# Edge pass of a graph attention layer: a batch's work laid over three steps of the loop, with doubled one-hot tiles

### What does this kernel compute?

```python
def _L0_gnn_ref(feat, src, dst, W, attn_l, attn_r):       # feat = layernorm(x)
    ft = (feat @ W).reshape(n, H, D)                      # 8 heads of 32
    a1 = jnp.einsum('nhd,hd->nh', ft, attn_l)
    a2 = jnp.einsum('nhd,hd->nh', ft, attn_r)
    e = jax.nn.leaky_relu(a1[src] + a2[dst], negative_slope=ALPHA)
    m = jax.ops.segment_max(e, dst, num_segments=n)
    ex = jnp.exp(e - m[dst])
    s = jax.ops.segment_sum(ex, dst, num_segments=n)
    alpha = ex / s[dst]
    msg = ft[src] * alpha[:, :, None]
    out = jax.ops.segment_sum(msg, dst, num_segments=n)
    return jax.nn.elu(out.reshape(n, H * D))
...
x = x + _L0_gnn_ref(_layernorm(x, axis=-1), src, dst, L0_gnn_W, L0_gnn_attn_l, L0_gnn_attn_r)
```

### What does the change do?

The loop's step now holds work of more batches at a time. TensorE begins a step with the sums of batch b, then looks up batch b+1, folds, counts and brings batch b+2, and spreads batch b+3. Before, it began a step with the bringing of batch b and ended it with that same batch's sums. VectorE and ScalarE are reordered to match. `src_hot` and `cell_hot` have two buffers each, and their waits go back two batches. One of the two exponentials, the copy in PSUM, is gone. The masks are split into parts with semaphores of their own. The counts of batch b+2 are stored after a wait for their last part. GpSimd's code is the same, but the bringing that it waits for comes a step sooner in TensorE's order.

```diff
     def quarter(self, k):
-        return self.q * (4 * NBT) + self.i * 4 + k + OPEN + 1
+        return self.q * (4 * NBT) + self.i * 4 + k + 2 * UNITS + 1
...
-    with eng.Fori(0, BODIES) as k:
+    with eng.Fori(0, BODIES - 1) as k:
         for u in range(BUF):
-            step(*[Batch(q, k, u + n) for n in range(4)])
-    for u in range(TAIL):
-        step(*[Batch(q, BODIES, u + n) if u + n < TAIL else None for n in range(4)])
+            step(*[Batch(q, k, u + n) for n in range(6)])
+    for u in range(BUF + TAIL):
+        step(*[Batch(q, BODIES - 1, u + n) if u + n < BUF + TAIL else None for n in range(6)])
...
-        src_hot, cell_hot, rows_to = sb("src_hot", [128, CB, 128], BF16), sb("cell_hot", [128, CB, CELLS], BF16), sb("rows_to", [128, CB // 2, 128], BF16)
+        src_hot, cell_hot, rows_to = two("src_hot", [128, CB, 128], BF16), two("cell_hot", [128, CB, CELLS], BF16), sb("rows_to", [128, CB // 2, 128], BF16)
...
-            for sem in (hot_ready, row_ready, built, laid):
-                sp.sem_inc(sem, UNITS)
+                        brought, spots_ready, looked, arg_ready, own_ready, ex_kept, summed, part_ready, placed, merged, last_ready, gap_ready)
+            for sem in (hot_ready, row_ready, built, laid, msg_ready):
+                sp.sem_inc(sem, 2 * UNITS)
...
             def fetch_crow(b):
                 at = b.i * BE
+                sp.wait_ge(own_ready, b.count(2))
                 sp.wait_ge(near_ready, b.count(2))
...
+                def step(b, one, two, three, four, five):
+                    at_b, at_one, at_two, at_three = [start_of(x) if x else None for x in (b, one, two, three)]
+                    if four:
+                        fetch_crow(four)
+                    if two:
+                        keep_tops(two, at_two)
+                    if three:
+                        fetch_tops(three, at_three)
                     clear_slots(b)
+                    if two:
+                        sp.wait_ge(laid, two.quarter(UNITS - 1))
+                        keep_counts(two)
                     keep_state(b, at_b)
-                    if nxt:
-                        fetch_state(nxt, at_nxt)
-                    if after:
-                        keep_counts(after)
+                    if one:
+                        fetch_state(one, at_one)
...
+                b0, b1, b2 = [Batch(q, 0, u) for u in range(3)]
                 count(b0, 0)
                 count(b0, 1)
                 spread_chunks(b0)
                 count(b0, 2)
                 count(b0, 3)
                 fold_chunks(b0)
-                for k in range(UNITS):
-                    count(b1, k)
-
-                def step(b, nxt, after, later):
-                    bring(b)
-                    if nxt:
-                        spread_chunks(nxt)
-                    look_up(b)
-                    if after:
-                        count(after, 0)
-                        count(after, 1)
-                    if nxt:
-                        fold_chunks(nxt)
-                    if after:
-                        count(after, 2)
-                        count(after, 3)
+                count(b1, 0)
+                count(b1, 1)
+                bring(b0)
+                look_up(b0)
+                spread_chunks(b1)
+                fold_chunks(b1)
+                bring(b1)
+                spread_chunks(b2)
+                count(b1, 2)
+                count(b1, 3)
...
+                def step(b, one, two, three, four, five):
                     sum_up(b)
+                    if one:
+                        look_up(one)
+                    if two:
+                        fold_chunks(two)
+                        count(two, 0)
+                        count(two, 1)
+                        bring(two)
+                    if three:
+                        spread_chunks(three)
+                    if two:
+                        count(two, 2)
+                        count(two, 3)
                     place_sums(b)
...
             def fade(b):
-                act.wait_ge(look_ready, b.count())
+                act.wait_ge(gap_ready, b.count())
...
             def weigh(b):
                 act.wait_ge(arg_ready, b.count())
-                nc.scalar.activation(ex, arg[b.side][:], ACT.Exp).then_inc(ex_ready, 1)
...
-                act.wait_ge(built, b.quarter(2 * half + 1 - UNITS))
+                act.wait_ge(built, b.quarter(2 * half + 1 - 2 * UNITS))
...
+                def step(b, one, two, three, four, five):
                     keep_sums(b)
-                    if after:
-                        copy_left(after)
-                    if later:
-                        row_hots(later, 1)
+                    if one:
+                        weigh(one)
+                    if three:
+                        copy_left(three)
+                    if two:
+                        lay(two, 0)
+                        lay(two, 1)
+                    if one:
+                        fade(one)
+                    if three:
+                        bring_rows(three)
+                        row_hots(three, 0)
+                        row_hots(three, 1)
+                        last_hots(three)
+                    if two:
+                        lay(two, 2)
+                        lay(two, 3)
...
+            def mark_own(b):
                 dve.wait_ge(crow_in[b.side], b.by_side())
-                dve.wait_ge(fo_ready, b.count(1))
-                first = column(cfirstw, b).broadcast_to([128, 128])
-                nc.vector.tensor_tensor(hot_w[b.side][:], crow[b.side][:], first, ALU.is_equal)
-                nc.vector.tensor_tensor(nrow[b.side][:], crow[b.side][:], first, ALU.not_equal).then_inc(near_ready, 1)
+                nc.vector.tensor_tensor(hot_w[b.side][:], crow[b.side][:], column(cfirstw, b).broadcast_to([128, 128]), ALU.is_equal).then_inc(own_ready, 1)
+
+            def mark_others(b):
+                dve.wait_ge(crow_in[b.side], b.by_side())
+                nc.vector.tensor_tensor(nrow[b.side][:], crow[b.side][:], column(cfirstw, b).broadcast_to([128, 128]), ALU.not_equal).then_inc(near_ready, 1)
 
             def cell_hots(b, k):
...
-                dve.wait_ge(built, b.quarter(k - UNITS))
+                dve.wait_ge(built, b.quarter(k - 2 * UNITS))
...
+                nc.vector.tensor_tensor(pick[b.side][:], bc(columns(crel, b), 2, W8), bc(numbers[:, 0:W8], 1, CB), ALU.is_equal).then_inc(masks_ready, 1)
+
+            def mark_sums(b):
+                dve.wait_ge(summed, b.count(2))
+                nc.vector.tensor_tensor(blocks[b.side], bc(columns(drel, b), 2, W8), bc(numbers[:, 0:W8], 1, CB), ALU.is_equal)
...
             def batch_tops(b):
                 t = tops[b.side]
                 dve.wait_ge(folded, b.count())
+                dve.wait_ge(fo_ready, b.count(2))
...
+                nc.vector.scalar_tensor_tensor(out=t[:, 3:5, :], in0=zz[b.side][:], scalar=0.2, in1=zz[b.side][:], op0=ALU.mult, op1=ALU.max).then_inc(look_ready, 1)
+                dve.drain()
+                nc.vector.tensor_tensor(gap[b.side][:], t[:, 4, :], t[:, 3, :], ALU.subtract).then_inc(gap_ready, 1)
...
             def messages(b):
-                dve.wait_ge(ex_ready, b.count())
+                dve.wait_ge(ex_kept, b.count())
                 for r in range(QJ):
                     m = heads[b.slot][:, r:CB:QJ, :, 0:HD]
-                    nc.vector.tensor_tensor(m, m, bc(ex[:, r:CB:QJ, :], 3, HD), ALU.mult).then_inc(msg_ready, 1)
-
-            def merge(b, nxt):
+                    nc.vector.tensor_tensor(m, m, bc(heads[b.slot][:, r:CB:QJ, :, HD], 3, HD), ALU.mult).then_inc(msg_ready, 1)
+
+            def merge(b):
...
+                batch_tops(b1)
+
+                def window(was, b, one, two, three, four):
+                    if one:
+                        spread_tops(one)
+                    if two:
+                        chunk_tops(two)
+                    if was:
+                        merge(was)
+                    if one:
+                        arguments(one)
+                    if two:
+                        batch_tops(two)
+                    if one:
+                        mark_places(one)
+                        messages(one)
+                    if three:
+                        mark_own(three)
+                        mask_batch(three)
+                        for k in range(UNITS - 1):
+                            cell_hots(three, k)
+                    if two:
+                        mark_sums(two)
+                    if four:
+                        mark_others(four)
+
+                window(None, b0, b1, b2, b3, b4)
+                each_batch(dve, q, window)
...
```

(174 more changed lines are left out.)

5 lines of the change are left out of this document (removed).

### What does the profiler show before the change?

One profiled execution on the slowest core, in us unless ns is written; L12 is line 12 of the kernel. 1 busy time (PEld: TensorE's weight loads), 2 busy tenths in 40 slices (PEclk: granted clock), 3 DMA queues, 4 the chain that ended last, 5 costly groups with the idle time before them and its releaser, 6 DMA issues. The chain is left out here.

```text
span 2613.1 us, 37320 instructions
## 1 busy us (share of the span) xinstructions
PE 1737.6 (66%) x10023; PEld 1246.0 (48%) x10023; DVE 1251.4 (48%) x2638; ACT 1028.8 (39%) x2371; POOL 1067.4 (41%) x1178
## 2 busy tenths in 40 slices
PE   5455665565665566566565634698589997299986
PEld 4222332332333333233233323587379996288875
DVE  7555565566566566566566665211631025321114
ACT  3454554455455455455455423243420002022223
POOL 2655455455455555555545307233120103522221
PEclk9667777777677767777767766799799997599997
DMA  7344444454444444444444332575459962366644
GB/s 215 105 117 122 111 133 125 111 134 122 114 128 125 118 125 128 118 120 129 121 117 132 95 98 81 169 227 185 169 120 274 254 189 71 109 201 216 216 149 150
DMA packets 275021, 375.29 MB, mean 144 GB/s; under 512 B 64697, under 2 KB 213491, under 8 KB 274792
## 3 DMA queue, kind: packets, MB, share of 16 engines
q1 hardware_dynamic: 211648, 203.72, 28.1%
q0 software_dynamic: 50208, 141.48, 19.6%
q10 hardware_dynamic: 13078, 29.08, 3.3%
HBM read 247.01 MB, written 127.55 MB: 143 GB/s over the span
## 5 line engine op out<-in xcount | busy, mean ns | idle before, releaser
L546 POOL DMA_INDIRECT f_buf<-ftab,scol x806 | 766.1, 951 | 670.7 <-PE ps L671 404.3
L684 PE MATMUL ps<-f_buf,f_hot_e 128*32 128x272 f32 x1632 | 303.2, 545 | 404.8 <-issue 391.0
L684 PEld LDWEIGHTS ps<-f_buf,f_hot_e 128*32 128x32 f32 x1632 | 87.2, 132 | 594.1 <-issue 575.9
L773 ACT CAST f_stage<-ps 128x450 f16<-128x450 f32 x204 | 99.4, 538 | 580.9 <-remote 563.0
L877 DVE TENSOR_TENSOR f_cell_hot<-ps,hots 128x1800 bf16<-128x1800 f32 x155 | 313.8, 2027 | 3.5 <-issue 3.5
L657 PE MATMUL ps<-f_cell_hot,f_src_hot 128*128 128x450 bf16 x816 | 198.5, 378 | 136.2 <-issue 82.4
L894 DVE TENSOR_REDUCE f_bm<-ps 128x8 f32<-128x1024 f32 x51 | 62.4, 1224 | 444.5 <-remote 437.1
L763 ACT ACTIVATE f_rows_to<-iota,f_now_row 128x128 bf16<-128x128 f32 x816 | 249.5, 390 | 9.4 <-issue 9.3
L924 DVE TENSOR_TENSOR f_buf<-f_buf,ps 128x1024 f32<-128x1024 f32 x204 | 234.7, 1212 | 12.3 <-issue 11.6
L657 PEld LDWEIGHTS ps<-f_cell_hot,f_src_hot 128*128 128x128 bf16 x816 | 77.5, 104 | 235.3 <-issue 185.3
L1746 POOL DMA_INDIRECT ys<-y_y,y_to x68 | 66.4, 977 | 204.6 <-DVE y_y L1835 194.2
(11 more groups left out here) (432 smaller groups left out, 3009.3 us busy)
## 6 DMA issues: line engine op xcount, KB each, us to landing
y_wts<-in_L_ffn_w_dram SPq DMA_DIRECT2D x68, 512.0 KB, 4.1
xs<-zero_rows SPq DMA_DIRECT2D x33, 1032.0 KB, 21.8
counts<-f_stage SPq DMA_DIRECT2D x51, 450.0 KB
x_wts<-in_L_ffn_expert_w_dram SPq DMA_DIRECT2D x84, 256.0 KB
xs<-zero_rows SPq DMA_DIRECT2D x51, 403.1 KB
g_loaded<-counts ACTq DMA_DIRECT2D x10, 1350.0 KB, 15.1
f_buf<-ftab,scol POOLq DMA_INDIRECT x806
y_xr<-xs SPq DMA_DIRECT2D x34, 258.0 KB
```

What stands on the lines that cost most here:

```text
L546: nc.gpsimd.indirect_dma_start(out=buf[u][:, j, :], out_offset=None, in_=s.ftab, in_offset=bass.IndirectOffsetOnAxis(ap=s.scol[:, b * CB + ...
L684: last = nc.tensor.matmul(acc[quad * QUAD:(quad + 1) * QUAD, :], flat_e[b.side][:, at:at + QUAD], buf[b.slot][:, quad * QJ + r, :], start= ...
```

### How fast was the old version?

| | us |
|---|---|
| median of 3 runs | 2608.46 |
| lowest and highest | 2600.8 and 2610.31 |
| the profiled execution, own time | 2614.92 |
| its span in the profile | 2613.1 |

### What was expected?

No engine is full: a stall during gathers and a 5 us chain after it make a 29 us batch. At 26.5 us, 2.5 us less in some 47 batches saves 118 us, giving 2490 us, range 2370 to 2600.

### Faster or slower?

New time over old: 0.979, so faster.

The changed kernel takes 2558.22 us in the median (10 runs, 2533.65 to 2581.22) against 2608.86 us before (10 runs): 50.6 us less, where 118 were forecast. The ratio is 0.979, with an interval of 0.975 to 0.982; it is taken over fast runs alone, without 2574.89 and 2581.22, and stands for some 55 us. Its runs lie further apart than those of the kernel before (2600.8 to 2614.82). The profiled execution took 2539.28 us, 19 us less than the median, and that of the kernel before 2614.92 us, 6 more than its median, so the two traces show some 25 us more gain than the medians do.

What follows compares the result with a forecast made beforehand.

Steps and rivals of the forecast that it cites:

- the sum that the forecast started from: Edge pass: 29 us a batch before, 26.5 us after, 2.5 us less in each of some 47 batches, 118 us.
- The 26.5 us forecast for a batch after the change: Edge pass: between 26 us by GpSimd's wait and 27.6 us by VectorE's bound, with a little progress in the stall.
- The stall: Edge pass: after about 14 us of free running the other engines nearly stop, until some 3 us after the gathers end.
- The long idle times without a visible releaser: Edge pass: VectorE idles 9.83 us and ScalarE 11.69, taken for an effect of gather traffic that the change leaves.
- A batch takes 29 us before: Edge pass, kernel before: 29 us from one batch's first gather to the next's, GpSimd issuing gathers for 20.9 of them.
- The placing and bringing leave the path: End of a batch: copy, placing and bringing leave the 5 us chain; GpSimd waits only for sums, 24 + 1.7 = 26 us.
- VectorE's work as the bound, 26.5 us: VectorE's 17.6 us a batch: 14 free, 3.6 after the stall, 27.6 us; with a little progress in it 26.5.
- The rest of the sum: Whole kernel: 2.5 us less in each of some 47 edge-pass batches, or 118 us, giving 2490 us.
- The doubled one-hots add nothing, and the dropped exponential is off the path: Edge pass: neither the doubled one-hots nor the dropped exponential was given any effect on the time.
- Gathers without a gap as the way to a slower kernel: Edge pass: endless stall, the other engines crawl, a batch takes 30 us or more, 2660 us in all; slower had chance 0.10.

### Why the forecast had the direction right and the size wrong

The kernel took 50.6 us less, where 118 were forecast.

The main cause of the gain is in GpSimd's waits for the bringing of the tops or for the sums before a batch's gathers: they fell from 404.3 to 280.3 us in the pass, in the profiled executions, while the gathers themselves grew by 57 us. Two parts of the change bring this. With the new order (the placing moved in TensorE's order) and the exponential back in PSUM the kernel took 2579.41 us, 29.4 less than the 2608.85 before; with the old order and the exponential in SBUF alone it took 2588.47 us, 20.4 less. In the new order, again with the placing moved, the exponential in SBUF was worth 28.4 us (2551.03 us).

The main cause of the missing part is in the sum that the forecast started from. It took a batch of the kernel before at 29 us, and the mean is 28.2. Over 47 batches this is 38 of the 118 us. The pass's two ends, left out of the sum, cost 9 us more. With both put right the forecast would have been 71 us less, and the two profiled executions are 75.6 us apart. The medians lie 25 us closer together than these two executions, and that is the rest. The 26.5 us forecast for a batch after the change is no part of the error in size, since the profiled execution had 26.6.

Nor was the agreement at 26.5 us earned: the forecast was a steady pace, and the batches took from 18 to 45 us, from one maximum over a batch to the next. The stall stayed, as forecast, and the new order is no shorter in itself. With no gathers after the fourth batch, a batch takes 18.4 us in the old order and 19.8 in the new; with them the same forty batches took 28.2 and 27.0 us. What the new order changes is what is still to be done when the stall falls. A break of about 4 us in each batch's gathers brought both orders to nearly the same time, 0.951 and 0.953 of the kernel before, but in the new order GpSimd's own issuing was then the limit, so this does not show what the new order is worth without the stall.

Point by point:

- *The long idle times without a visible releaser are an effect of the gather traffic, and the change leaves them in place.* Right. Without gathers they are gone, and with the gathers broken off in the middle of a batch the others start again 3.3 us after the last one.
- *A batch takes 29 us before.* This is the step whose size failed. It was one interval between two batches' gathers, and one of the two longest of the steady part, which runs from 27.4 to 29.0 us; the mean from one maximum over a batch to the next is 28.2 us over the whole pass. Taken 47 times, the 0.8 us are 38 of the 118. The mean was to be had from the same trace.
- *The placing and bringing leave the path, and GpSimd waits only for the sums, some 1.7 us after the stall.* Right for some batches (24.2 us in a good one, with a wait of 2.8 us), wrong as a rule. What failed in the mechanism is that every batch would meet the stall at the same point of its work. In the old order the multiplications were done when it came. In the new one it came before the maximum over the batch too, and then 5 to 15 us of work were left: VectorE idled 24.8 us once, and GpSimd then 14.7 us. GpSimd's mean wait before a batch came down from 8.1 to 5.7 us.
- *VectorE's work as the bound, 26.5 us.* The profiled execution had 26.6 us, but this is a mean of batches of 18 to 45 us, not a steady pace that VectorE sets; the agreement is luck. That execution was also 19 us faster than the median.
- *The rest of the sum.* The pass's two ends were left out: its first maximum came 3.3 us later, and from the last maximum to the last merge 21 us passed instead of 15, which makes about 9 us.
- *The doubled one-hots add nothing, and the dropped exponential is off the path.* The second half is wrong. With its PSUM copy gone, the multiplications have both inputs in SBUF and lengthen gathers beside them to as much as 1.97 us: 73 take over 1.1 us, and all together 57 us more than before. Yet this part of the change alone made the kernel 20.4 us faster. That the longer gathers pay for themselves isn't shown and isn't refuted. Holding GpSimd for 1.19 us in each batch, with the operand as before, made the kernel 7.2 us slower, but that run also put a drain of 1.4 us between the bringing and each batch's first gather, some 67 us in the pass. Whether the gain comes from the longer gathers, from the shorter ScalarE work or from the wait that changed with it stays open.
- *Gathers without a gap as the way to a slower kernel.* It came true for six pairs of batches in the pass, which took 51 to 58 us a pair, but not for all. Two batches of the kernel before take 56.4, so a pair was up to 5 us shorter and at most about 1 us longer.

### What carries over to other kernels?

Before work is moved to shorten a chain, find out what a stall would do to the new order: if engines idle together with no visible releaser, run the pass with the suspected traffic left out, since that shows both what the stall costs and whether the new order is any shorter (here 18.4 and 19.8 us, so it wasn't). Where the stall fell at another point of each step, the times scattered (2533.65 to 2581.22 us, against 2600.8 to 2614.82 before). A period read off one interval is not the period of the pass. Breaking the traffic up was worth more than the reordering: 129 us against 51. And a delay put in as a test is to be timed in its own trace first: here memsets and drains made breaks of 4 and 7 us that were meant to be 1.2 and 3 to 4.5, and a drain of 1.4 us may have hidden what a hold brought.

### What did the runs show of the hardware?

With indirect gathers issued by GpSimd every 1.25 us, VectorE, ScalarE and TensorE nearly stop 12 to 14 us into the burst (VectorE 13.9 us and ScalarE 12.1 us after the first gather, at 805.32 us, of a batch in the kernel before) and go on 3 to 4 us after it ends, wherever in the batch that is: at 829.0 us after a burst's end at 826.2, at 426.3 after two bursts that ended at 422.0, and at 816.2 after 812.9 where the burst was broken off for 4 us. With a hold of 1.19 us in the burst they went on in part before its end (VectorE at 806.17 us, the last gather at 807.99). What it is in the gathers that holds the others was not isolated: neither their bytes nor the number of descriptors was changed alone. "Runtime: NRT & Kernel Launch" of the Trainium skill (Instruction fetch mechanics) says that each sequencer fetches its instructions by a DMA queue of its own; a fetch that waits behind gathers would look like this. The trace of the kernel before speaks against it as far as it goes: from 300 to 1290 us its instruction queues carried six packets of 8 KB, none of them during one of VectorE's 35 long idle times. It shows only two such queues, so fetches that it doesn't record aren't ruled out, and no run tests this.

A drain of GpSimd directly behind gathers leaves 2.2 to 2.3 us before the next memset, against 0.12 us between later memsets with a drain each. Before a batch's first gather, 8 us after the last one, it cost 1.4 us. What it waits for isn't shown.

Gathers that run beside a multiplication with both inputs in SBUF take up to 1.97 us, against 0.94 beside the same multiplication with one input in PSUM (mean over the pass 1021 and 951 ns). With the new order and the input back in PSUM the mean is 952 ns.
